# Reading a slot's table values once, three slots ahead, for all four of its transfers

## The edit

The first row, the expert and the mark of a slot are read by one function, `fetch`, three slots ahead, and kept in registers for the slot's four transfers. The expert and the mark are read by one call, and the reads do without a bounds check at run time. The wait for a pass's table moves from the first `load_wb1` of the pass into `fetch`, which stands at the head of the loop's body, before `store_y` of the slot before.

```diff
-            def entry(s, what, top):
+            entries = {}
+
+            def fetch(s):
+
                 p, k = divmod(s, NS)
-                return sp.value_load(tab[p % 2][0:1, k, what:what + 1], min_val=0, max_val=top)
+                if k == 0:
+                    sp.wait_ge(dve_tab, p + 1)
+                (row,) = read(tab[p % 2][0:1, k, 0:1], ROWS - W)
+                e, fresh = read(tab[p % 2][0:1, k, 1:3], E - 1)
+                entries[s] = row, e, fresh
+
+            def read(cells, top):
+                return nc.values_load_multi_w_load_instructions(
+                    cells, engines=(mybir.EngineType.SP,), min_val=0, max_val=top,
+                    skip_runtime_bounds_check_because="the counts of a half's tokens bound its table")[1]
 
             def load_wb1(s):
                 p = s // NS
-                if s % NS == 0:
-                    sp.wait_ge(dve_tab, p + 1)
                 if s >= 2:
                     sp.wait_ge(act_gelu, 2 * s - 2)
-                e, new = entry(s, 1, E - 1), entry(s, 2, 1)
+                row, e, fresh = entries[s]
                 sp.dma_start(wb1[s % 2][:].bitcast(fp32),
                              pk1_d[p // 2 * E:p // 2 * E + E][bass.ds(e, 1)].rearrange("o p f -> p (o f)"),
-                             cond=(new != 0)).then_inc(ld_wb1[s % 2], 16)
+                             cond=(fresh != 0)).then_inc(ld_wb1[s % 2], 16)
...
@@ load_wb2(s): the same two lines as in load_wb1
@@ load_xs(s):
-                row = entry(s, 0, ROWS - W)
+                row, e, fresh = entries[s]
@@ store_y(s):
-                row = entry(s, 0, ROWS - W)
+                row, e, fresh = entries.pop(s)
...
+            for s in range(3):
+                fetch(s)
             load_wb1(0)
             load_wb2(0)
             load_wb1(1)
@@ -527,6 +539,8 @@
                 load_wb1(g0 + 2)
                 for k in range(NS):
                     g = g0 + k
+                    if g + 3 < NP * NS:
+                        fetch(g + 3)
                     if k > 0:
                         store_y(g - 1)
```

More of the change, by code:

```diff
@@ L486, in load_wb2 @@
                     sp.wait_ge(dve_ys, s - 1)
-                e, new = entry(s, 1, E - 1), entry(s, 2, 1)
+                row, e, fresh = entries[s]
                 sp.dma_start(wb2[s % 2][:],
                              pk2_d[p // 2 * E:p // 2 * E + E][bass.ds(e, 1)].rearrange("o p f -> p (o f)"),
-                             cond=(new != 0)).then_inc(ld_wb2[s % 2], 16)
+                             cond=(fresh != 0)).then_inc(ld_wb2[s % 2], 16)
             def load_xs(s):
```

## What the kernel has to compute

```python
# x: 16 x 256 tokens of width 128 (4096 tokens)
xn = _layernorm(x)
out = x + attention(xn) + ffn(xn)   # attention: 27 chosen queries for each of the 16 rows

def ffn(x):                         # 4 layers, 4 experts, two of them for each token
    for l in range(4):
        logits = x @ router_w[l] + router_b[l]
        vals, idx = top_k(softmax(logits), 2); vals = vals / vals.sum(-1, keepdims=True)
        comb = sum_k vals[k] * one_hot(idx[k])                    # weight of each expert
        xe = layernorm(x) * g[l] + b[l]                           # for each expert
        y  = gelu(xe @ w1[l] + b1[l]) @ w2[l] + b2[l]             # 128 -> 512 -> 128
        x  = sum_e comb[e] * (x + y[e])
    return x
```

## Baseline

| | before |
|---|---|
| median of 3 runs | 1116.7 us (1113.78 to 1118.56) |
| the profiled execution | 1120.55 us, its span 1118.8 us |
| TensorE matmuls (PE) | 872.9 us busy, 78% |
| TensorE weight loads (PEld) | 788.7 us, 70% |
| VectorE (DVE) | 686.1 us, 61% |
| ScalarE (ACT) | 441.3 us, 39% |
| GpSimd (POOL) | 433.6 us, 39% |
| granted TensorE clock, mean | 0.907 of full speed |

### One profiled run, no edit

The page is one execution under the profiler, slowest core; times in us unless marked ns, Lnnn a source line. Parts: engine busy times, 40 slices in busy tenths (PEclk is TensorE's granted clock), DMA queues, the critical chain, the costliest instruction groups (busy, mean ns, idle before and its releaser), DMA issues.

```text
span 1118.8 us, 21575 instructions
## 1 busy us (share of the span) xinstructions
PE 872.9 (78%) x6119; PEld 788.7 (70%) x6119; DVE 686.1 (61%) x2676; ACT 441.3 (39%) x1086; POOL 433.6 (39%) x464
## 2 busy tenths in 40 slices
PE   5999989788768986889759887789868888776720
PEld 2869979677658875778759776688757888666620
DVE  6838898578523764776756767577647766342212
ACT  3334444323134542544433453354344455243300
POOL 3101101603200553635637263564546365550046
PEclk8999999999879988889979998899989999899965
DMA  9991000201133333424333363244444533464122
GB/s 298 416 338 42 39 38 4 74 38 57 72 104 117 115 102 114 143 85 126 112 93 107 122 192 101 82 137 147 131 127 137 161 98 102 139 195 130 48 59 73
DMA packets 117703, 134.66 MB, mean 120 GB/s; under 512 B 14560, under 2 KB 89424, under 8 KB 117584
## 3 DMA queue, kind: packets, MB, share of 16 engines
q1 hardware_dynamic: 104056, 107.01, 30.0%
q0 software_dynamic: 12288, 25.19, 7.3%
q10 hardware_dynamic: 1240, 1.08, 0.4%
HBM read 136.49 MB, written 58.74 MB: 175 GB/s over the span
## 4 chain that ended last, share of the span: by engine, by line
PE 43%; DVE 18%; SPq 16%; issue 11%; DMA 7%; POOL 3%; ACT 2%; DVEq 0%; POOLq 0%
PE bank L1720 11%; SPq L470 10%; PE bank L1595 8%; DMA xs<-xs_d 5%; PE bank L1705 3%; PE bank L1772 2%; PE bank L1706 2%; PE bank L1707 2%; SPq L507 2%; PE bank L1584 2%; PE bank L1586 2%; PE bank L1585 2%; SPq L488 2%; PE bank L1686 2%; PE bank L1601 2%
## 5 line engine op out<-in xcount | busy, mean ns | idle before, releaser
L611 ACT ACTIVATE hid<-bank,wb 128x256 f32<-128x256 f32 x456 | 179.8, 473 | 301.0 <-PE bank L1707 300.9
L769 POOL DMA_INDIRECT w<-ys_d,idx x192 | 185.1, 964 | 195.3 <-DMA ys_d<-ysb 139.6
L1720 PE MATMUL bank<-wb,hid 128*128 128x128 f32 x1824 | 241.2, 289 | 6.7 <-issue 6.2
L1720 PEld LDWEIGHTS bank<-wb,hid 128*128 128x128 f32 x1824 | 231.7, 204 | 17.7 <-issue 15.8
L777 POOL DMA_INDIRECT xs_d<-xh,idx x192 | 188.3, 981 | 113.4 <-issue 51.7
L1705 PE MATMUL bank<-xT_hi,wb 128*128 128x256 f32 x456 | 145.4, 319 | 26.2 <-issue 19.0
L1222 DVE TENSOR_TENSOR xT_lo<-bank,xT_hi 128x256 fp32r<-128x256 f32 x114 | 47.4, 420 | 165.6 <-ACT xT_hi L618 145.3
L1706 PE MATMUL bank<-xT_hi,wb 128*128 128x256 f32 x456 | 135.7, 298 | 0.0
L1707 PE MATMUL bank<-xT_lo,wb 128*128 128x256 f32 x456 | 135.3, 297 | 0.0
L593 ACT ACTIVATE hid<-bank,bias 128x512 f32<-128x512 f32 x128 | 85.1, 687 | 118.7 <-PE bank L1586 118.4
L1233 DVE TENSOR_TENSOR ysb<-bank,wb 128x256 f32<-128x256 f32 x114 | 48.1, 422 | 134.2 <-PE bank L1720 73.1
(11 more groups left out here) (275 smaller groups left out, 1432.7 us busy)
## 6 DMA issues: line engine op xcount, KB each, us to landing
wb<-pk_d SPq DMA_DIRECT2D x114, 514.0 KB
wb<-pk_d SPq DMA_DIRECT2D x114, 320.0 KB
xs<-xs_d SPq DMA_DIRECT2D x114, 128.0 KB, 2.4
ys_d<-ysb SPq DMA_DIRECT2D x114, 128.0 KB
xs_d<-xs SPq DMA_DIRECT2D x2, 4608.0 KB, 27.1
ys_d<-xs SPq DMA_DIRECT2D x2, 4608.0 KB, 34.6
pk_d<-wb SPq DMA_DIRECT2D x12, 512.0 KB, 3.0
raw<-in_L_ffn_w SPq DMA_DIRECT2D x4, 1024.0 KB, 7.7
```

Source lines behind the costliest of these rows:

```text
L611: ins = A.activation(hid[s % 2][:, f, 0:W], bank[(2 * s + i) % NH_PS][:, (f % 2) * W:(f % 2 + 1) * W], ACT.Gelu, bias=wb1[s % 2][:, 2 * F ...
L769: G.indirect_dma_start(out=gy[:, t % RING, k], out_offset=None, in_=ys_d[r % 2][:, :], in_offset=bass.IndirectOffsetOnAxis(ap=idx[r % 2][: ...
L1720: ins = T.matmul(ys_ps[:, t * D:(t + 1) * D], hid[s % 2][:, f, t * P:(t + 1) * P], wb2[s % 2][:, f * D:(f + 1) * D], start=(f == 0), stop= ...
```

## Timing with the edit

Run time went down by 4.8%.

The changed kernel takes 1062.7 us (median of 4 runs, 1060.97 to 1063.03) beside 1116.39 us for the kernel before (4 runs): the ratio is 0.9517, 95% interval 0.9494 to 0.954, a gain of 53.7 us. The profiled execution has a span of 1061.3 us, 57.5 us shorter than before.

What follows compares the result with a forecast made beforehand. The issuing queue was taken to pace much of the passes, with TensorE's 158 us idle as cap; less 10 us at each of six pass starts and 20 to 25 us for VectorE, some 75 us gained: 1116.7 - 75 = 1042 us, range 1008 to 1078.

Steps and rivals of the forecast that it cites:

- the queue which issues the transfers: In the six passes of 19 slots, the SyncE queue, holding 16% of the span, paces much of the time, not TensorE.
- its reads of the table: Six reads a slot at 0.55 us each are 3.3 us, more than half of the queue's cycle.
- the queue's 5.85 us a slot: Where the queue never waits, one slot costs it 5.85 us from one store to the next.
- 4.9 us for TensorE: TensorE is busy 562.28 us in the passes' 720 us, or 4.9 us a slot, less than the queue's 5.85.
- the second piece of a read: In each table read, a piece of 0.15 us after the 0.27 us load, which may be the bounds check.
- 1.6 to 2.5 us off the queue's slot: Three values in two unchecked calls replace six reads, bringing the queue's slot to about 3.4 to 4.2 us.
- TensorE's idle time in the passes: Caps the gain in the six passes: 720 - 562 = 158 us.
- The 60 us for the pass starts: 10 us of TensorE idle time stays at each of six pass starts, waiting for a first transfer and its transposes.
- the term for VectorE: Another 20 to 25 us of TensorE's idle time in the passes is left to VectorE's attention chains.
- the clock: More gain than forecast comes if TensorE's clock rises with denser work; no size given.
- The way to the other side: A late table holds up the store and next loads at a pass's first read, two or three us a pass; slower 0.03.

## Afterwards

### Why the prediction was right, and one of its terms too small

**The cause.** The prediction said that the queue which issues the transfers, not TensorE, paced much of the six passes of 19 slots, and that its reads of the table were more than half of its work. That is shown. Before, 16% of the chain of waits lay in that queue, after it 1%. Everything that shortens the queue's slot shortens the kernel, whichever way: six reads without the bounds check took 0.9618 of the time before, three reads with it 0.9555, two calls without it 0.9517. With all six checked reads kept, and only moved three slots ahead, the kernel took 0.9905. With the two calls moved back behind the store and a weight load it took 0.9498, no different from 0.9517. So the main cause of the 53.7 us is the work that the queue executes for a slot: 684 checked reads became 228 unchecked ones. That the reads stand three slots ahead, and that they are off the way from a finished slot to its transfers, is worth about one per cent where all six are kept, and nothing that the runs show where two are left.

**Where the queue was the pace.** The prediction set the queue's 5.85 us a slot against 4.9 us for TensorE, 562.28 us of busy time between 370 and 1090 us shared over 114 slots. That stretch leaves out the first 60 us of the passes, and it mixes two cases. From the first rows' transfer on, TensorE was busy 5.5 us a slot in the first five passes (523.83 us in 95 slots), close to the queue, and 4.0 us in the last (76.66 in 19). So in the profiled executions 26.85 us of the gain came from the last pass alone, as much as from the five others together.

**The bounds check.** The prediction left open whether the second piece of a read, 0.15 us, was the check. It was, and more: without it reads start 0.30 us apart in place of 0.55, and a slot of the queue with all six reads takes 4.28 us in place of 5.85. The prediction put the whole change at 1.6 to 2.5 us off the queue's slot; the check alone gave 1.57, and the queue of the changed kernel waits too much for its own pace to be read. Check and sharing are not two gains to be added: either alone brings the queue (4.28 us, and 3.6 to 3.95 us with three checked reads) below the 5.5 us that TensorE was busy for a slot of the first five passes, and then the other has little left to do there. In the last pass, where TensorE needs 3.4 to 3.5 us, the queue stays in the chain with either alone, and both together still shorten that pass: 82.50 us without the check, 78.83 us with three checked reads, 75.23 us with both. Dropping the check alone brought 3.8%, sharing and reading ahead with the check kept brought 4.5%, both 4.8%.

**The term that was too small.** 1042 us were forecast and 1062.7 measured, within the range: a gain of 75 us was expected and 53.7 came. The prediction took TensorE's idle time in the passes as the cap, and left of it 10 us at each of six pass starts and 20 to 25 us to VectorE's attention chains, 82 us in all. From the first to the last rows' transfer TensorE was idle 148 us before (748.83 - 600.49) and 111 us after (695.13 - 584.02): what stays is some 29 us more. The 60 us for the pass starts were not too little: all waits for rows are 35.6 us, and the waits for the first hidden matmul behind them 1.24 to 1.29 us a pass. What was too small is the term for VectorE, and ScalarE is missing beside it. The records name 10.4 and 14.8 us of waits on VectorE at two places of the attention, and 41.3 us at the first hidden matmul of a slot (L1719) as "issue", which hides their cause. The program waits there for `xT_lo`, which VectorE makes by a subtraction from what ScalarE has written to `xT_hi`. The timeline of the kernel after shows one such wait (start us, us, engine, line, operation):

```profile
483.30 0.42 DVE L1151 TENSOR_REDUCE r_pref<-r_scan 128x32 f32<-128x256 f32 x1
483.93 0.42 DVE L1236 TENSOR_TENSOR xT_lo<-bank,xT_hi 128x256 fp32r<-128x256 f32 x1 [0.21 <-DVE r_pref L1151]
484.46 0.55 PE L1719 MATMUL bank<-xT_hi,wb 128*128 128x256 f32 x1 [3.77 <-issue]
```

TensorE begins 0.11 us after VectorE's subtraction for `xT_lo`, which stood in order behind the ranking of the tokens for the next pass. Apart from the six pass starts, 23 waits at L1719 end in this way, 0.10 to 0.11 us behind such a subtraction; they are 35.1 us, where the kernel before has 14.6 us of them. In 15 of the 23 (18.6 us) the subtraction came right behind other work of VectorE, as here. In the other 8 (16.5 us) VectorE was done with its work before, and the subtraction began 0.03 to 0.04 us behind ScalarE. One of these:

```profile
391.48 1.28 ACT L576 ACT_TABLE_LOAD   x1
...
394.31 0.39 ACT L632 CAST xT_hi<-bank 128x256 fp32r<-128x256 f32 x1
394.73 0.42 DVE L1236 TENSOR_TENSOR xT_lo<-bank,xT_hi 128x256 fp32r<-128x256 f32 x1 [2.42 <-ACT xT_hi L632]
```

In all 8, ScalarE had come from the attention's exponentials, spent 1.28 us on a table load (L576), then computed four GELUs, and only then cast `xT_hi`. So a gain that the queue gave up was taken in part by the order of work on VectorE and on ScalarE.

**A help that the sum did not contain.** From the first rows' transfer to the end the profiled execution became 53.4 us shorter. Only 39.9 us of that are idle time of TensorE; 13.5 us are its busy time, 594.7 in place of 608.2 us for the same 4446 matmuls. The granted clock was 0.93 in place of 0.92 in the first five passes and 0.93 in place of 0.90 in the last; no run separates its part. The prediction's sum gave back idle time alone, and named the clock only as a way to more. With 39.9 us alone the time would have been some 1076 us, at the edge of the range of 1008 to 1078; that it came out nearer the forecast is in part luck.

**How much the attention caps.** In the first five passes the change gained 26.85 us, in the last, nearly free of attention, as much again. With the attention left out of both kernels the five passes gained 94.2 us, and the two kernels stood at 1077.33 and 950.27 us, one execution each. The cap was therefore the work of the attention in the same slots. In the changed kernel, leaving it out made the five passes 105.8 us shorter (619.90 to 514.07), and TensorE's busy time in them fell by 106.5 us (516.87 to 410.38), while its idle time stayed at 103.0 and 103.7 us. So by these sums the cap is TensorE's own time for the attention; the attention's waits went too, but other waits took their place. No run takes the waits away alone.

**The way to the other side.** The prediction named a late table, waited for ahead of the store, as the way to a slower kernel. The queue shows no wait on a table after the change: in the passes, its waits are for slot results and GELU.

**A rule beside the rows.** The Trainium skill, "Perfetto Trace Analysis", section "What 'DMA-bound' means", lists the issuing engine's sequencer as one of the limits of a kernel's transfers, where its track shows solid DMA slices, and says that large descriptors are what matter then. Here the sequencer held 16% of the chain although its track was not solid (a slot of 5.85 us has four issues of 0.09 to 0.40 us); and large descriptors were not what mattered, as the transfers stayed as they were and the bound went with the reads between them.

### What to carry to other kernels

Count what a DMA-issuing queue executes between its transfers, not only the transfers: register reads, their checks and address arithmetic do not show as busy time of any engine, but they did show in the chain of waits, and from one store to the next they gave the pace of 5.85 us a slot. Compare that pace with what the other engines need for the same slot in each stage, and add up what TensorE waits for on all of them, in-order work on VectorE and ScalarE included, before the idle time is booked as gain. Once the queue was below that pace here, further cuts or an earlier place brought little.

### What the runs showed of the hardware

A read of the table into a register took 0.27 us in the records, and two in a row stood 0.29 to 0.30 us apart; with the check at run time 0.55. The Trainium skill, "DMA: Bandwidth & Descriptors", section "Latency and other measured facts", gives a floor of about 600 ns for a `tensor_load`; the runs here show less than half of it for the bare load, and near it for a load with its check.

The check was dearer than its one visible piece of 0.15 us: without it a slot with six reads took 4.28 us in place of 5.85, about 0.26 us less a read.
